# Full attention: value products one key tile at a time, behind two of every three score products

## The edit

A stage `weigh(t)` now issues one key tile (two matmuls) in place of a pair (four). It stands behind steps with i % 3 of 1 and of 2 (an even tile behind the first, the odd one behind the second), and the last four tiles of a head stand behind steps 0 to 3 of the lag L_OUT. The wait on the exponentials is for the tile's own. The number of matmuls, their operands, their PSUM places and their sums stay the same, as do the counts of `pv_done`.

```diff
-                def weigh(pair):
+                def weigh(t):
                     def stage(n, u):
-                        if pair == 0:
+                        if t == 0:
                             pe.wait_ge(va_ready, n + 1)
                             wait_reuse(pe, sum_done, n, 1)
-                        pe.wait_ge(p_ready, n * NX + 3 * pair + 3)
-                        for t in (2 * pair, 2 * pair + 1):
-                            for a in range(2):
-                                at = 32 * (2 * (t % 2) + a)
-                                last = nc.tensor.matmul(ps_o[at:at + 32, 0:QH], va[:, u, t, :],
-                                                        pm[:, t % PM * QN + a * QH:t % PM * QN + (a + 1) * QH],
-                                                        start=(pair == 0), stop=(pair == WT // 2 - 1))
-                        last.then_inc(pv_done, 1)
+                        pe.wait_ge(p_ready, n * NX + 3 * (t // 2) + 2 + t % 2)
+                        for a in range(2):
+                            at = 32 * (2 * (t % 2) + a)
+                            last = nc.tensor.matmul(ps_o[at:at + 32, 0:QH], va[:, u, t, :],
+                                                    pm[:, t % PM * QN + a * QH:t % PM * QN + (a + 1) * QH],
+                                                    start=(t < 2), stop=(t >= WT - 2))
+                        if t % 2 == 1:
+                            last.then_inc(pv_done, 1)
                     return stage
...
-                    if i >= 8 and i % 3 == 2:
-                        order.append((lag, weigh((i - 8) // 3)))
-                    if i in (1, 2):
-                        order.append((L_OUT, weigh(WT // 2 - 3 + i)))
+                    if i >= 7 and i % 3:
+                        order.append((lag, weigh(2 * ((i - 7) // 3) + i % 3 - 1)))
+                    if i < 4:
+                        order.append((L_OUT, weigh(WT - 4 + i)))
```

## The program it belongs to

```python
s = jnp.einsum('bhtd,bhsd->bhts', q, k) / scale
m = jnp.max(s, axis=-1, keepdims=True)
e = jnp.exp(s - m)
num = jnp.einsum('bhts,bhsd->bhtd', e, v)
den = jnp.sum(e, axis=-1, keepdims=True) + EPS
out = (num / den).transpose(0, 2, 1, 3).reshape(B, T, H * D)
```

## The kernel as it stood

| | before |
|---|---|
| median of 3 runs | 1755.13 us (1751.87 to 1757.61) |
| profiled execution's own time | 1759.17 us |
| its span on the slowest core (core 7) | 1757.2 us |
| spans of the 8 cores | 1740.3 to 1757.2 us |
| mean granted TensorE clock, core 7 | 0.923 |
| PE / DVE / ACT / POOL busy share of the span | 85% / 70% / 58% / 28% |
| heads of the full attention, core 7 | about 1155 to 1433 us of the span |
| PE / DVE / ACT busy from 1240 to 1280 us | 36.87 / 32.09 / 28.21 us of 40 |

### Profiler output for the unedited kernel

How to read it: one execution, slowest core, us unless ns; L and a number is a source line. 1 busy time by engine, 2 the same in 40 slices (tenths; PEclk the granted TensorE clock), 3 DMA queues, 4 the chain that set the end, 5 groups by cost and what they waited for, 6 DMA issues and landing times. The chain is left out here.

```text
span 1757.2 us, 34617 instructions; the slowest of 8 cores (1740.3 to 1757.2 us)
## 1 busy us (share of the span) xinstructions
PE 1490.1 (85%) x12526; PEld 1106.2 (63%) x12526; DVE 1236.5 (70%) x3067; ACT 1016.3 (58%) x2494; POOL 484.9 (28%) x648
## 2 busy tenths in 40 slices
PE   5699987689998898799997896799999986877777
PEld 2476764368787788587876884444444444666667
DVE  4845885589987565699986655288888826854754
ACT  4322533668887544588885442257777754763662
POOL 1463772154453000545430003100000015402310
PEclk9797987799999999999999997779999998989888
DMA  4000100021000100210001003422222102011100
GB/s 110 25 25 25 28 3 2 14 60 37 16 10 6 40 13 1 73 33 15 13 6 42 25 19 93 139 60 65 53 72 62 53 1 79 10 50 52 35 7 15
DMA packets 42856, 65.36 MB, mean 37 GB/s; under 512 B 8426, under 2 KB 26496, under 8 KB 41024
## 3 DMA queue, kind: packets, MB, share of 16 engines
q1 hardware_dynamic: 41472, 62.04, 12.5%
q0 software_dynamic: 288, 0.79, 0.1%
q10 hardware_dynamic: 928, 0.34, 0.1%
HBM read 51.78 MB, written 8.52 MB: 34 GB/s over the span
## 5 line engine op out<-in xcount | busy, mean ns | idle before, releaser
L2416 DVE TENSOR_REDUCE ah_mpart<-ah_ps_m 128x1 f32<-128x1024 f32 x192 | 228.1, 1216 | 55.3 <-PE ah_ps_m L2456 55.2
L2377 ACT ACTIVATE ah_pm<-ah_ps_s 128x512 f32<-128x512 f32 x384 | 204.6, 598 | 60.3 <-PE ah_ps_s L2474 55.6
L2456 PE MATMUL ah_ps_m<-ah_k_st,ah_q_st 48*128 48x512 f32 x384 | 154.5, 481 | 26.8 <-DVE ah_mpart L2416 14.9
L1455 POOL TENSOR_TENSOR wa_turned<-wa_by_cos,wa_by_sin 128x1024 f32<-128x1024 f32 x43 | 102.2, 2377 | 264.0 <-DVE wa_by_sin L1587 264.0
L1507 ACT ACTIVATE wa_pr<-wa_pr,wa_nmx 128x256 f32<-128x256 f32 x336 | 166.9, 508 | 9.0 <-DVE wa_nmx L1635 7.9
L2474 PEld LDWEIGHTS ah_ps_s<-ah_q_st,ah_k_st 50*128 50x128 f32 x512 | 82.3, 190 | 96.2 <-ACT ah_pm L2377 76.8
L2474 PE MATMUL ah_ps_s<-ah_q_st,ah_k_st 50*128 50x512 f32 (+1 forms) x512 | 136.9, 378 | 4.4 <-issue 2.0
L1447 POOL TENSOR_TENSOR wa_rn<-wa_rn,consts 128x16 f32<-128x16 f32 x43 | 126.9, 2951 | 3.6
L1525 ACT ACTIVATE wa_pT<-wa_ps_p 128x512 f32<-128x512 f32 x168 | 92.0, 596 | 59.4 <-PE wa_ps_p L1764 59.4
L1629 DVE CUSTOM_DVE_ANT_0 wa_pr<-wa_ps_s,wa_mask 128x256 f32<-128x256 f32 x336 | 121.7, 418 | 3.1 <-PE wa_ps_s L1828 3.1
L1764 PE MATMUL wa_ps_p<-identity,wa_pr 128*128 128x128 f32 x672 | 102.8, 287 | 24.6 <-ACT wa_pr L1516 20.3
(11 more groups left out here) (317 smaller groups left out, 4412.7 us busy)
## 6 DMA issues: line engine op xcount, KB each, us to landing
lw_stage<-in_l_w_dram SPq DMA_DIRECT2D x36, 256.0 KB, 3.7
ah_k_st<-k_parts SPq DMA_DIRECT2D x32, 256.0 KB
lw_stage<-in_l_wqkv_dram SPq DMA_DIRECT2D x24, 256.0 KB, 4.4
wa_table_in<-in_l_table_all_dram SPq DMA_DIRECT2D x32, 128.0 KB, 2.1
k_parts<-ai_parts SPq DMA_DIRECT2D x16, 256.0 KB
ah_k_st<-k_parts SPq DMA_DIRECT2D x32, 128.0 KB
ah_q_st<-q_parts SPq DMA_DIRECT2D x32, 96.0 KB
late<-inner SPq DMA_DIRECT2D x42, 63.5 KB
```

The source lines that it names most:

```text
L1455: nc.gpsimd.tensor_tensor(turned[:, :, :], by_cos[:, :, :], by_sin[:, :, :], ALU.add).then_inc(sum_done, 1)
L2377: nc.scalar.activation(pm[:, i % RING * COLS:(i % RING + 1) * COLS], ps_s[i % 3][:, :], ACT.Exp, scale=DF ** -0.5).then_inc(p_ready, 1)
L2416: nc.vector.reduce_max(mpart[:, u, i // 2, i % 2:i % 2 + 1], ps_m[i % 2][:, :, :].rearrange("p a k -> p (a k)"), AX_X).then_inc(max_done, 1)
L2456: mm = nc.tensor.matmul(ps_m[i // 2 % 2][:, i % 2, :], q_st[MAX_ROWS, u, t * P:(t + 1) * P].bitcast(F32R), k_st[MAX_ROWS, u, ch * COLS:(ch ...
```

## Timing with the edit

New time over old: 1.0464, so slower.

| | before | after |
|---|---|---|
| median | 1753.5 us (4 runs, 1751.66 to 1757.61) | 1836.08 us (4 runs, 1832.81 to 1923.17) |
| ratio after / before | | 1.0464, 95% interval 1.0439 to 1.0490 |
| span of the slowest core | 1757.2 us | 1833.1 us |
| mean granted TensorE clock, core 7 | 0.923 | 0.917 |
| first to last exponential (ACT, L2377) | 1155.6 to 1431.8 us: 276.2 us | 1148.1 to 1504.2 us: 356.1 us |

One of the four runs after, 1923.17 us, was in a slower state in which the cores of one die show a lower granted clock, and the ratios in this text go by the other runs. The change makes the kernel 82.6 us slower, and the heads of the full attention alone are 79.9 us longer. What lies ahead of them took 7.5 us less in this execution, what lies behind them 3.5 us more (325.4 and 328.9 us).

The account below looks back on a forecast made before the run. PE bounds the heads: 24 x 0.33 + 16 x 0.75 + 0.7 = 20.6 us a head, with waits about 21.4 against 17.2, so 4.2 x 16 = 67 us more. Forecast 1822 us, range 1795 to 1850.

Parts of the forecast that it names:

- the four matmuls of a pair of key tiles run side by side in four column groups of the array: Value products in the heads: a pair's eight instructions run as two rounds, four abreast, holding PE for 0.79 us.
- a lone tile still needs both rounds of the streaming: Value products after the split: one tile fills two of four column groups, yet holds PE for an estimated 0.75 us.
- The rival: Half a value-product group takes 0.39 us, saving about 1 us of waits a head: 1739 us; faster by over 0.3% got 0.03.
- the finer stages and their earlier waits gain nothing: Value-product stages: the even tile's earlier release hides only waits that PE no longer has.
- The sum, 4.2 us a head and 67 us: Heads: 20.6 us of PE work plus 0.5 to 1 us of waits, about 21.4 against 17.2 us, over 16 heads.
- the price of the score steps next to a change-over: Score steps in the sum: all 24 a head were counted at 0.33 us each.
- The group: Single-tile value products in the sum: 16 groups a head at an estimated 0.75 us each.
- The transposes: Transposes of a head on PE: 0.7 us a head in the sum.
- the waits that were left: PE's waits in a head after the change: 0.5 to 1 us.
- That waits would be swallowed: PE's waits on DVE and ACT, some 2 us a head, shrink to 0.5 to 1 us as both have slack.

## Afterwards

### Why the prediction was right, with one term of its sum too small

The main cause of the measured outcome: TensorE (PE) was the engine nearest to its limit in the heads of the full attention, and the change lets each group of value products fill only half of its columns while it streams for as long as before. A group of one tile holds PE for 0.77 us, a group of two tiles held it for 0.79 us, and there are 16 groups a head in place of 8. A head went from 17.23 to 22.27 us, times 16 heads 81 us of the measured 82.6 us (1753.5 to 1836.1 us). About three quarters of the added work of PE are the empty columns, the rest are the eight additional change-overs a head between score products and value products.

**That the four matmuls of a pair of key tiles run side by side in four column groups of the array.** Right, and shown from two sides. With the matmuls of a pair put two abreast (in seven of a head's eight groups), and nothing else changed, a group took 1.42 us in place of 0.79 and the kernel 1802.9 us (ratio 1.0247 to runs of the kernel before taken beside it). With the changed kernel's value products doubled into the two empty column groups the kernel took 1838.4 us, against 1836.1 us: 1024 instructions more, and a head took 22.48 us in place of 22.27. The Trainium skill says the same of such tiles under "TensorEngine Tiling (Array Packing)", section Key Properties: different tiles can load weights and multiply in parallel. The rows of this case agree: four instructions in flight before, two after.

**That a lone tile still needs both rounds of the streaming, and so holds PE for 0.75 us.** Right: it holds PE for 0.76 and 0.77 us. A matmul is two instructions in the trace; a round is the time in which the first, or the second, instructions of all matmuls of a group run abreast, and the second ones start about 0.35 us behind the first. The rival, that half a group takes half the time (0.39 us) and the kernel ends at 1739 us, fell with this number.

**That the finer stages and their earlier waits gain nothing.** Right: with the single-tile stages kept and only the two tiles put next to each other, the kernel took 1756.9 us (ratio 0.9979, 0.9941 to 1.0017).

**The sum, 4.2 us a head and 67 us.** Its main mis-sized term is the price of the score steps next to a change-over: all 24 of a head were counted at 0.33 us each. A step that stands alone between two groups of value products takes 0.43 us, and once groups stand behind two of three steps, ten of the 24 do, where one did before: 10 x 0.10 = 1.0 us a head that the sum didn't have. The group was 0.02 us too small (0.77, 16 x 0.02 = 0.3 us a head). The transposes, put at 0.7 us with no row behind it, hold PE for 0.47 us in the trace, and the waits that were left came out a little under the forecast, which took 0.4 us back. A head took 22.3 us where 21.4 were forecast; 0.9 x 16 = 14 us, as much as the measured 1836.1 us lies above the forecast of 1822.

How much is width and how much change-over depends on where one counts. By the time of a head, 3.0 of the 5.04 us came with seven of eight groups put two abreast (20.2 against 17.2 us), and 2.05 with the step from there to the changed kernel (22.3 against 20.2 us), in which the eighth group loses its width too. By PE's own work, the width is 8 x 0.63 = 5.0 us a head (1.42 less 0.79, eight times), and the change-overs are about 1.9: 8 x 0.12 in the groups (two of 0.77 against one of 1.42) and 9 x 0.10 in the score steps. Of these 6.9 us, 1.9 went into waits of PE that the kernel before had, so that 5.04 were left. That waits would be swallowed the prediction had right: the matmuls of one kind of score product waited 14.9 us for DVE before and 2.3 us after, while DVE and ACT wait 115 and 117 us for PE after, 55 each before.

**The clock.** The prediction had no term for it, and the outcome needs none: both kernels begin the heads at 1.2 GHz and have a granted clock of 1.00 in nearly all later stretches (the kernel before has one at 0.83, from 1230 to 1250 us, where a head took 20.7 us; the changed one has none). But it isn't safe in variants. With eight tiny groups of 8 columns added a head to the kernel before, the head took 18.2 us at the full clock, which gives 15 us, and the kernel was 46 us slower (ratio 1.0264): on five of its eight cores TensorE kept 1.2 GHz until 1202 to 1212 us, where in the kernel before it had risen by 1164 us on every core, and it fell to it again later.

### What to carry to other kernels

Small matmuls that fill different column groups of the array should be issued back to back, with nothing that needs the full width between them: here two of four column groups held the array for 0.77 us and all four for 0.79. Before splitting a batch of them for finer waits, count rounds and not instructions, and add the change-over on both sides of each new batch. Where the splitting can't be avoided, the free column groups take further work at almost no cost (0.01 us a group here).

### What the runs showed of the hardware

- A change from the score products, which fill all columns, to column-group products and back has a price of its own. Two matmuls of 8 columns hold PE for 0.16 us from their start to the next weight load, and a score step between two groups takes 0.43 us where one that follows another takes 0.33. The Trainium skill ("TensorEngine Tiling (Array Packing)", Key Properties) states that changing the tiling mode drains the engine; the rows agree with that, though they don't show a drain as such.
- PE busy throughout is not enough for the full clock. With each tile's queries cut into four quarters of 192 columns, windows show PE busy 10.00 of 10 us at a clock of 0.50 (1.2 GHz), on all eight cores and through all 16 heads, and a head takes 28.9 us. In the changed kernel, whose matmuls take 384 columns, the heads begin at the same time (1147 us) and also at 1.2 GHz, and the clock is 0.98 from 1160 to 1170 us and 1.00 behind that. The Trainium skill ("TensorE: Matmul & The Clock Gate", What's actually happening) says that the throttled state is the default and that activity releases it. The busy time of the profile doesn't tell the two apart: the kernel with 1.00 and the kernel with 0.50 both show PE busy at 99 to 100%. Which property of the shorter matmuls kept the clock down was not tested.
